# A two-tile ring for the whole products, and the direct sum moved to the middle of the step

## The chip, the cores and the metric

The kernel runs on one core of one Trainium2 chip. The time is the device time of one execution in microseconds (us); three runs before the change gave 1119.18, 1120.65 and 1121.29 us, so the median is 1120.65 us. One of these executions was profiled.

The engines are called PE (TensorE, matrix multiplications; PEld is its weight load), DVE (VectorE), ACT (ScalarE), POOL (GpSimd) and SP (SyncE, here used only to start DMAs). Each has its own instruction stream; they meet only at semaphores.

## The reference

A recommendation tower. For each of 1024 samples, 32 embedding rows of 32 numbers are looked up and go through a three-layer compressed interaction network (CIN), whose outputs go with 16 dense numbers through a three-layer perceptron:

```python
e = jnp.stack([tbl_0[ids[:, 0]], ..., tbl_31[ids[:, 31]]], axis=1)      # 1024 x 32 fields x 32
for i, (W, b) in enumerate(zip(Ws, bs)):                                # W0, W1: 128 outputs; W2: 1 output
    z = jnp.einsum('bhd,bmd,ohm->bod', h, x, W.reshape(O, H, F))        # h starts as x
    z = jax.nn.relu(z + b[None, :, None])
    if i < n_layers - 1:
        half = O // 2
        h, direct = (z[:, :half, :], z[:, half:, :])
    else:
        direct = z
    directs.append(direct)
out = jnp.sum(jnp.concatenate(directs, axis=1), axis=-1)                # 1024 x 129: 64 + 64 + 1 direct outputs
y = relu(relu([out, dense] @ W_top1 + b_top1) @ W_top2 + b_top2) @ W_top3
```

Everything is float32. The einsum is computed as products of h and x elementwise (DVE), followed by matrix multiplications with W (PE).

## The kernel before

The 1024 x 32 columns (sample, embedding position) are cut into 32 chunks of 1024 columns; `over_chunks` unrolls the first four and the last four chunks and loops over the rest four at a time, so that each engine has a `step(c, u, group)` for chunk c. Steps of an engine follow each other without a barrier.

In step c each engine does this, in this order:

- **DVE** (lines 653 to 681): `products0(c+1)`, two products for layer 0 of the next chunk (each 128 x 2048 numbers, a "pair" of tiles), a small `split_rest16` and `layer2`; the split products A10 and A12 of layer 1; `products1(c)`, the two whole products of layer 1; `product16(c+2)`; A20 and A22; the remainder of A12; A30 and A32; the remainders of A22 and A30; and last `sum_direct(c-1)`, the sum over the embedding positions of the direct outputs.
- **PE** (lines 820 to 845): layer 0 pair 0 of chunk c+1, the split product A32 of chunk c-1, layer 0 pair 1, `layer0_pairs16`, the two whole pairs of layer 1, two small multiplications for layer 2 (`u_ps`), and then the split products A10, A12, A20, A22, A30 of chunk c.
- **ACT** (lines 1050 to 1075): rounds each split product to its upper part (`round_products`, L1007), moves the rolled h into PSUM (`copy_roll`, L1024), and does the biases and relus that empty the PSUM accumulators: `relu1` (L990, L994), `relu0_h` (L973), and at the end of the step `relu0_direct(c+1)` (L980).
- **POOL** (lines 387 to 411): computes the remainder (`lo`, L384) of A32 of chunk c-1, then of A10 and A20 of chunk c, and starts eight indirect gathers (L371) for chunk c+3: six between A32 and A10, two after A20. Each `lo` has a `window`, a semaphore that it waits for without using its data: it says beside which DVE work the instruction shall run.
- **SP** stores the gathered rows to DRAM, and loads them back in the layouts that the products need; it rolls h.

A split product is written to one of four slots of `raw`, rounded into `prod_hi` by ACT, and the remainder raw - hi goes into `prod_lo` (three slots). A10 and A30 share raw slot 0, A12 and A32 slot 1, A20 has slot 2, A22 slot 3. PE multiplies hi x w_hi, lo x w_hi and hi x w_lo.

A whole product is used by PE as it is. There are four in a chunk's step. They have three places: `prod` slot 0, `prod` slot 1 and, for the second of layer 0, `raw` slot 3, which is also that of A22 (lines 189 and 190):

```python
pairs0 = prod[:, 0, :, :], raw[:, RAW_SLOT[A22], :, :]
pairs1 = prod[:, 0, :, :], prod[:, 1, :, :]
```

So A22 waits until PE has used the second layer 0 pair of chunk c+1 (line 603), and the second layer 1 product waits only for that of the chunk before (line 645). `prod_ready` counts whole products made, `prod_used` those that PE has multiplied; `first0(c)` and `first1(c)` are the numbers of a chunk's first product of each layer.

Of the kernel before, what the change touches and what calls it, by code (L numbers as in the profile page):

```python
# [125 lines left out]

def build_tower(nc, gather_ids, row_base, table, w0, w0_swapped, w1_whole, w1_split, w2, b0, b1, b2,
                dense_t, wt1a, wt1b, bt1, wt2, bt2, wt3, out):  # L130
    with ExitStack() as ctx:
# [55 lines left out]
        x_base1 = raw[:, RAW_SLOT[A20], 0, :]  # L187

        pairs0 = prod[:, 0, :, :], raw[:, RAW_SLOT[A22], :, :]
        pairs1 = prod[:, 0, :, :], prod[:, 1, :, :]  # L190
# [149 lines left out]
        def _(pool):  # L340
# [46 lines left out]
            def step(c, u, group):  # L387
# [3 lines left out]
                if not_first(c) and pool_makes_last_lo(c - 1 if isinstance(c, int) else c):  # L391
                    if not_first(c, 2):
                        lo(c - 1, A32, direct_summed, c - 1, lo32_ready)
                    else:
                        lo(c - 1, A32, lo_ready, lo_count(c - 1, A30), lo32_ready)
# [121 lines left out]
        def _(dve):  # L517
# [29 lines left out]
            def products0(c, u, group):  # L547
# [16 lines left out]
                for k in range(1 if is_first(c) else 0, PAIRS0):  # L564
                    for b in range(k * PAIR, (k + 1) * PAIR):
                        dve.wait_ge(x_roll_loaded[s][b], (c - s + 2) * 8)
                    if k == 0:
                        wait(dve, prod_used, first0(c) - 1)
                    elif not_first(c, 2):
                        dve.wait_ge(lo_ready, lo_count(c - 2, A22))  # L570
                    elif not_first(c):
                        dve.wait_ge(prod_used, PAIRS0)
                    whole(pairs0[k], twice(base), x_roll[:, s, k * PAIR:(k + 1) * PAIR, :])
# [8 lines left out]
            def split_product(c, u, r):  # L582
# [19 lines left out]
                if r == A22 and not is_last(c):  # L602
                    dve.wait_ge(prod_used, first0(c + 1) + PAIRS0)
# [632 lines left out]
```

## Time and profile before

| | us |
|---|---|
| median of three runs | 1120.65 |
| the profiled execution, whole | 1120.65 |
| its span in the trace | 1118.9 |
| PE busy | 1074.6 (96%) |
| DVE busy | 1057.9 (95%) |
| POOL busy | 859.1 (77%) |
| ACT busy | 721.9 (65%) |

The span begins with the first instruction and ends with the last; 1.75 us of the execution lie around it. PE and DVE are both busy almost throughout, so busy time alone does not tell which of them sets the pace; it has to be read from who waits for whom in a step. The granted TensorE clock is 0.989 of full over the span.

### The profile page before, as it was taken

Reading aid. Unit: us, or ns where it says so; the run is one execution under the profiler, and the core shown is the slowest. Engines: PE = TensorE matmul, PEld = TensorE weight load, DVE = VectorE, ACT = ScalarE, POOL = GpSimd, SP = SyncE. Lnnn points to the kernel's source line nnn. Section 1 sums busy time; section 2 is a strip of 40 time slices with the busy share of each in tenths; the row PEclk is TensorE's granted clock in tenths of the full one; section 3 lists DMA queues with packets and bytes.
Section 4 is the critical chain, followed back from the end, with each engine's and each line's share of the span. In section 5 each row is a group of like instructions: output and inputs, shape, how many; then the busy total and the mean of one; then the engine's idle time right before and its main releaser. Section 6 shows DMA issues by size and latency. Waiting matters only on the chain.

```text
span 1118.9 us, 12243 instructions
## 1 busy us (share of the span) xinstructions
PE 1074.6 (96%) x3690; PEld 686.3 (61%) x3690; DVE 1057.9 (95%) x580; ACT 721.9 (65%) x613; POOL 859.1 (77%) x372
## 2 busy tenths in 40 slices
PE   3889999999999999999999999999999999999897
PEld 1356666666666666666666666666666666666565
DVE  1699999999999999999999999999999999999983
ACT  0267767666776766677666667766666777666655
POOL 6677888988888898888889888888988887854230
PEclk9889999999999999999999999999999999999999
DMA  6755544455554445555443555544446555443300
GB/s 185 222 179 162 157 126 144 142 172 178 150 170 122 143 139 169 177 154 168 128 140 134 168 177 154 167 140 136 133 161 177 168 153 148 132 137 114 97 1 0
DMA packets 73577, 162.98 MB, mean 146 GB/s; under 512 B 14785, under 2 KB 39874, under 8 KB 73554
## 3 DMA queue, kind: packets, MB, share of 16 engines
q1 hardware_dynamic: 53026, 148.09, 42.5%
q10 hardware_dynamic: 12336, 10.39, 2.9%
q0 software_dynamic: 8192, 4.21, 2.4%
q8 instruction: 11, 0.18, 0.1%
q14 instruction: 12, 0.10, 0.0%
HBM read 95.52 MB, written 8.39 MB: 93 GB/s over the span
## 4 chain that ended last, share of the span: by engine, by line
DVE 28%; PE 24%; issue 17%; DMA 16%; POOL 8%; ACT 3%; SPq 2%; ACTq 1%; DVEq 0%; POOLq 0%
PE z_ps L747 23%; DVE raw L604 11%; DVE prod L537 8%; DVE prod_lo L611 6%; DMA gathered<-in_table,rows_sb 6%; DMA x_part<-x_dram 5%; POOL gathered L371 5%; DMA x_dram<-gathered 3%; POOL prod_lo L384 3%; DMA x_roll<-x_dram 1%; ACT prod_hi L1007 1%; SPq L452 1%; DVE raw L537 1%; DVE raw L544 1%; SPq L427 1%
## 5 line engine op out<-in xcount | busy, mean ns | idle before, releaser
L384 POOL TENSOR_TENSOR prod_lo<-raw,prod_hi 128x2048 fp32r<-128x2048 f32 x94 | 433.1, 4607 | 143.2 <-DVE prod_lo L611 75.4
L371 POOL DMA_INDIRECT gathered<-in_table,rows_sb x256 | 421.2, 1645 | 69.7 <-issue 64.1
L1007 ACT CAST prod_hi<-raw 128x2048 fp32r<-128x2048 f32 x192 | 366.7, 1910 | 155.2 <-DVE raw L604 127.0
L604 DVE TENSOR_TENSOR raw<-mlp_ps,x_roll 128x2048 f32<-128x2048 f32 x192 | 430.2, 2281 | 3.0 <-ACT mlp_ps L1024 3.0
L747 PE MATMUL z_ps<-prod,w_sb 128*128 128x512 f32 x768 | 344.0, 598 | 6.5 <-DVE prod L537 6.5
L747 PE MATMUL z_ps<-prod_hi,w_hi 128*128 128x512 f32 x776 | 265.5, 422 | 10.6 <-POOL prod_lo L384 9.9
L611 DVE TENSOR_TENSOR prod_lo<-raw,prod_hi 128x2048 fp32r<-128x2048 f32 x98 | 250.6, 2582 | 0.5 <-issue 0.4
L747 PEld LDWEIGHTS z_ps<-prod,w_sb 128*128 128x128 f32 x768 | 146.9, 191 | 169.1 <-issue 163.1
L747 PE MATMUL z_ps<-prod_hi,w_lo 128*128 128x512 f32 x776 | 245.4, 396 | 0.0
L747 PE MATMUL z_ps<-prod_lo,w_hi 128*128 128x512 f32 x776 | 245.3, 396 | 0.0
L747 PEld LDWEIGHTS z_ps<-prod_hi,w_hi 128*128 128x128 f32 x776 | 144.3, 189 | 68.2 <-POOL prod_lo L384 20.5
L747 PEld LDWEIGHTS z_ps<-prod_lo,w_hi 128*128 128x128 f32 x776 | 146.3, 188 | 35.5
L747 PEld LDWEIGHTS z_ps<-prod_hi,w_lo 128*128 128x128 f32 x776 | 146.2, 188 | 35.6
L1024 ACT COPY mlp_ps<-h_roll 128x1024 f32<-128x1024 f32 x96 | 97.5, 1016 | 102.5 <-DVE raw L537 99.7
L537 DVE TENSOR_TENSOR prod<-h_roll,x_roll 128x2048 f32<-128x2048 f32 x64 | 143.6, 2285 | 0.7 <-PE z_ps L747 0.7
L747 PE MATMUL z_ps<-raw,w_sb 128*128 128x512 f32 x256 | 116.9, 600 | 3.1 <-DVE raw L537 3.1
L747 PEld LDWEIGHTS z_ps<-raw,w_sb 128*128 128x128 f32 x256 | 49.0, 192 | 54.1 <-issue 47.5
L980 ACT ACTIVATE direct<-z_ps,b_sb 64x1024 f32<-64x1024 f32 x32 | 35.8, 1117 | 68.1 <-DVE top_a L627 68.1
L973 ACT ACTIVATE h_roll<-z_ps,b_sb 64x1024 f32<-64x1024 f32 x64 | 71.1, 1110 | 9.2 <-PE z_ps L747 7.6
L537 DVE TENSOR_TENSOR prod<-mlp_ps,x_roll 128x2048 f32<-128x2048 f32 x30 | 68.3, 2276 | 1.0 <-DMA x_roll<-x_dram 1.0
L537 DVE TENSOR_TENSOR raw<-mlp_ps,x_roll 128x2048 f32<-128x2048 f32 x30 | 68.3, 2277 | 0.6 <-DMA x_roll<-x_dram 0.6
L990 ACT ACTIVATE h<-z_ps,b_sb 64x512 f32<-64x512 f32 x64 | 43.7, 683 | 4.2 <-PE z_ps L747 2.7
(75 smaller groups left out, 408.5 us busy)
## 6 DMA issues: line engine op xcount, KB each, us to landing
x_roll<-x_dram SPq DMA_DIRECT2D x128, 512.0 KB, 5.5
x_base<-x_dram SPq DMA_DIRECT2D x31, 512.0 KB, 3.7
h_roll<-h_roll SPq DMA_DIRECT2D x32, 448.0 KB, 3.5
h_roll<-h_roll SPq DMA_DIRECT2D x32, 384.0 KB, 4.4
h_roll<-h_roll SPq DMA_DIRECT2D x32, 320.0 KB, 4.9
x_dram<-gathered SPq DMA_DIRECT2D x64, 128.0 KB, 1.7
twice<-raw ACTq DMA_DIRECT2D x128, 64.0 KB, 2.1
h_roll<-h_roll SPq DMA_DIRECT2D x32, 192.0 KB, 5.0
```

What stands on the lines that cost most here:

```text
L371: nc.gpsimd.indirect_dma_start(gathered[:, u, g * DIM:(g + 1) * DIM], None, table, bass.IndirectOffsetOnAxis(ap=rows_sb[:, col:col + 1], a ...
L384: nc.gpsimd.tensor_tensor(prod_lo[:, LO_SLOT[r], :, :], raw[:, RAW_SLOT[r], :, :], prod_hi[:, HI_SLOT[r], :, :], ALU.subtract).then_inc(re ...
L427: sp.dma_start(to, gathered[:, u, :]).then_inc(x_stored[u % 2], 16)
L537: nc.vector.tensor_tensor(to, in0, in1, ALU.mult).then_inc(prod_ready, 1)
L604: nc.vector.tensor_tensor(raw[:, RAW_SLOT[r], :, :], twice(mlp_ps[:, :]), x_roll[:, s, k:k + PAIR, :], ALU.mult).then_inc(raw_ready, 1)
L611: nc.vector.tensor_tensor(prod_lo[:, LO_SLOT[r], :, :], raw[:, RAW_SLOT[r], :, :], prod_hi[:, HI_SLOT[r], :, :], ALU.subtract).then_inc(lo ...
L747: return nc.tensor.matmul(*args, **kw)
L973: nc.scalar.activation(h_roll[half * HID:(half + 1) * HID, 0, :], z0_ps[0:HID, :], ACT.Relu, bias=b0_sb[0:HID, :]).then_inc(h1_ready, 1)
L980: nc.scalar.activation(direct[0:HID, s, :], z0_ps[HID:P, :], ACT.Relu, bias=b0_sb[HID:P, :]).then_inc(direct0_ready, 1)
L990: nc.scalar.activation(h2[half * HID:(half + 1) * HID, :], z1_of(c)[0:HID, half * BANK:(half + 1) * BANK], ACT.Relu, bias=b1_sb[0:HID, :]) ...
L1007: nc.scalar.copy(prod_hi[:, HI_SLOT[r], :, :], raw[:, RAW_SLOT[r], :, :]).then_inc(hi_ready, 1)
L1024: nc.scalar.copy(mlp_ps[:, :], h_roll[:, a, :]).then_inc(roll_copied[a - 1], 1)
```

## The change

- The whole products get a ring of two: product n lies in `prod` slot n mod 2 (`slot0`, `slot1`), whatever its layer, and each waits until product n-2 has been used (`prod_used` at n-1). Raw slot 3 holds only A22 (and, at the start, the base of chunk 1, which moves there from slot 2). The waits that went with the shared slot go.
- `sum_direct(c-1)` on DVE moves from the end of the step to right behind `products1(c)`.
- `relu0_direct(c+1)` on ACT moves from the end of the step to behind the rounding of A22.
- On POOL five gathers stand ahead of the remainder of A10, one between those of A10 and A20, two behind. The window of A10 is now `direct_summed` at c (the moved sum), in place of `raw16_ready` at c+3; that of A32 is the remainder of A30 on DVE, in place of `direct_summed`.

```diff
+def slot0(c, u):
+    return first0(c if isinstance(c, int) else u + UNROLL) % RING
+def slot1(c, u):
+    return first1(c if isinstance(c, int) else u + UNROLL) % RING
...
-        x_base1 = raw[:, RAW_SLOT[A20], 0, :]
-        pairs0 = prod[:, 0, :, :], raw[:, RAW_SLOT[A22], :, :]
-        pairs1 = prod[:, 0, :, :], prod[:, 1, :, :]
+        x_base1 = raw[:, RAW_SLOT[A22], 0, :]
... POOL step
-                    if not_first(c, 2):
-                        lo(c - 1, A32, direct_summed, c - 1, lo32_ready)
-                    else:
-                        lo(c - 1, A32, lo_ready, lo_count(c - 1, A30), lo32_ready)
+                    lo(c - 1, A32, lo_ready, lo_count(c - 1, A30), lo32_ready)
...
-                    gather(*after, range(0, 6))
-                if not isinstance(c, int) or c + 2 < CHUNKS:
-                    lo(c, A10, raw16_ready, c + 3, lo10_ready)
+                    gather(*after, range(0, 5))
+                if is_first(c):
+                    lo(c, A10, prod_ready, first1(c) + WHOLE1, lo10_ready)
                 else:
-                    lo(c, A10, prod_ready, first1(c) + WHOLE1, lo10_ready)
+                    lo(c, A10, direct_summed, c, lo10_ready)
+                if more:
+                    gather(*after, range(5, 6))
                 lo(c, A20, lo_ready, lo_count(c, A12), lo20_ready)
... DVE
+            def whole(n, slot, in0, in1):
+                wait(dve, prod_used, n - RING + 1)
+                nc.vector.tensor_tensor(prod[:, slot % RING, :, :], in0, in1, ALU.mult).then_inc(prod_ready, 1)
... products0
-                    if k == 0:
-                        wait(dve, prod_used, first0(c) - 1)
-                    elif not_first(c, 2):
-                        dve.wait_ge(lo_ready, lo_count(c - 2, A22))
-                    elif not_first(c):
-                        dve.wait_ge(prod_used, PAIRS0)
... split_product
-                if r == A22 and not is_last(c):
-                    dve.wait_ge(prod_used, first0(c + 1) + PAIRS0)
... products1
-                    if k == 0:
-                        dve.wait_ge(prod_used, first1(c) - 1)
-                    elif not_first(c):
-                        dve.wait_ge(prod_used, first1(c) - 2 if not is_last(c) else first1(c))
... DVE step
                 if not_first(c):
                     products1(c, u)
+                    sum_direct(*later(c, u, group, -1))
...
-                if not_first(c):
-                    sum_direct(*later(c, u, group, -1))
... ACT step
                 round_products(c, A22)
+                if not is_last(c):
+                    relu0_direct(c + 1, u + 1)
...
                 copy_late(c, u, group)
-                if not is_last(c):
-                    relu0_direct(c + 1, u + 1)
```

DVE from A10 to the end of a step, with the semaphores that each instruction waits for. L604 is a split product, L611 a remainder, L627 the direct sum; `prod<-h_roll` are the whole products of layer 1. Before:

```order
L604 TENSOR_TENSOR raw<-mlp_ps,x_roll 128x2048 [waits lo32_ready,roll_copied1]
L537 TENSOR_TENSOR prod<-h_roll,x_roll 128x2048 [waits prod_used,h1_ready]
L537 TENSOR_TENSOR prod<-h_roll,x_roll 128x2048 [waits prod_used]
L544 TENSOR_TENSOR raw<-gathered,x_part 128x256 [waits twice16_ready,x_part16_loaded,gather_done1]
L604 TENSOR_TENSOR raw<-mlp_ps,x_roll 128x2048 [waits lo20_ready,roll_copied2]
L604 TENSOR_TENSOR raw<-mlp_ps,x_roll 128x2048 [waits prod_used,lo_ready,roll_copied2]
L611 TENSOR_TENSOR prod_lo<-raw,prod_hi 128x2048 [waits split_used,hi_ready]
L604 TENSOR_TENSOR raw<-mlp_ps,x_roll 128x2048 [waits lo10_ready,roll_copied3]
L604 TENSOR_TENSOR raw<-mlp_ps,x_roll 128x2048 [waits lo_ready,roll_copied3]
L611 TENSOR_TENSOR prod_lo<-raw,prod_hi 128x2048 [waits split_used,hi_ready] x2
L627 TENSOR_REDUCE top_a<-direct 128x4x8 [waits direct1_ready,direct0_ready]
```

The same piece of the changed kernel (its whole products are at L545, `product16` at L552):

```order
L604 TENSOR_TENSOR raw<-mlp_ps,x_roll 128x2048 [waits lo32_ready,roll_copied1]
L545 TENSOR_TENSOR prod<-h_roll,x_roll 128x2048 [waits prod_used,h1_ready]
L545 TENSOR_TENSOR prod<-h_roll,x_roll 128x2048 [waits prod_used]
L627 TENSOR_REDUCE top_a<-direct 128x4x8 [waits direct1_ready,direct0_ready]
L552 TENSOR_TENSOR raw<-gathered,x_part 128x256 [waits twice16_ready,x_part16_loaded,gather_done1]
L604 TENSOR_TENSOR raw<-mlp_ps,x_roll 128x2048 [waits lo20_ready,roll_copied2]
L604 TENSOR_TENSOR raw<-mlp_ps,x_roll 128x2048 [waits lo_ready,roll_copied2]
L611 TENSOR_TENSOR prod_lo<-raw,prod_hi 128x2048 [waits split_used,hi_ready]
L604 TENSOR_TENSOR raw<-mlp_ps,x_roll 128x2048 [waits lo10_ready,roll_copied3]
L604 TENSOR_TENSOR raw<-mlp_ps,x_roll 128x2048 [waits lo_ready,roll_copied3]
L611 TENSOR_TENSOR prod_lo<-raw,prod_hi 128x2048 [waits split_used,hi_ready] x2
```

The sum has moved up by eight instructions, and A22 has lost its wait for `prod_used`. The second `prod<-h_roll` waits for `prod_used` in both, but for another count: before for product 4c+1, which PE used a step earlier; now for 4c+3, the second layer 0 pair of chunk c+1, which PE takes in this step.

POOL in the loop, from the remainder of A32 (L384, L392 in the changed kernel) to the last gathers of the step (L371, L379). Before:

```order
L384 TENSOR_TENSOR prod_lo<-raw,prod_hi 128x2048 [waits direct_summed,split_used,hi_ready]
L303 ISA
L371 DMA gathered<-in_table,rows_sb 128x32 [waits late_copied,rows_made,ids_loaded]
L371 DMA gathered<-in_table,rows_sb 128x32 x5
L303 ISA
L384 TENSOR_TENSOR prod_lo<-raw,prod_hi 128x2048 [waits raw16_ready,split_used,hi_ready]
L303 ISA
L384 TENSOR_TENSOR prod_lo<-raw,prod_hi 128x2048 [waits lo_ready,split_used,hi_ready]
```

And in the changed kernel:

```order
L392 TENSOR_TENSOR prod_lo<-raw,prod_hi 128x2048 [waits lo_ready,split_used,hi_ready]
L311 ISA
L379 DMA gathered<-in_table,rows_sb 128x32 [waits late_copied,rows_made,ids_loaded]
L379 DMA gathered<-in_table,rows_sb 128x32 x4
L311 ISA
L392 TENSOR_TENSOR prod_lo<-raw,prod_hi 128x2048 [waits direct_summed,split_used,hi_ready]
L311 ISA
L379 DMA gathered<-in_table,rows_sb 128x32 [waits late_copied,rows_made,ids_loaded]
L311 ISA
L392 TENSOR_TENSOR prod_lo<-raw,prod_hi 128x2048 [waits lo_ready,split_used,hi_ready]
```

One gather has moved between the remainders of A10 and A20, and two windows have changed. PE's own order is the same.

## Rows read from the trace of the kernel before

**Rows 1.** Busy time by engine in three stretches: middle, start, end; columns in first line.
```profile
core 0: us, PE busy (x) PEld busy (x) DVE busy (x) ACT busy (x) POOL busy (x), PEclk, DMA share, GB/s
108.63:985.90 877.27, 870.48 (x3020) 558.51 (x3019) 875.22 (x467) 594.34 (x492) 744.65 (x310) 1.00 0.50 153
```
**Rows 2.** DVE's order of time, one step: start, length, line, what, count.
```profile
541.49 4.48 DVE L537 TENSOR_TENSOR prod<-h_roll,x_roll 128x2048 f32<-128x2048 f32 x2
545.89 0.42 DVE L544 TENSOR_TENSOR raw<-gathered,x_part 128x256 f32<-128x256 f32 x1
546.23 4.49 DVE L604 TENSOR_TENSOR raw<-mlp_ps,x_roll 128x2048 f32<-128x2048 f32 x2
550.62 2.92 DVE L611 TENSOR_TENSOR prod_lo<-raw,prod_hi 128x2048 fp32r<-128x2048 f32 x1
553.46 4.48 DVE L604 TENSOR_TENSOR raw<-mlp_ps,x_roll 128x2048 f32<-128x2048 f32 x2
557.86 4.84 DVE L611 TENSOR_TENSOR prod_lo<-raw,prod_hi 128x2048 fp32r<-128x2048 f32 x2
562.63 1.21 DVE L627 TENSOR_REDUCE top_a<-direct 128x1024 f32 x1
563.76 2.28 DVE L537 TENSOR_TENSOR prod<-mlp_ps,x_roll 128x2048 f32<-128x2048 f32 x1
...
568.26 0.90 DVE L579 TENSOR_TENSOR hi_lo<-twice,hi_lo 64x512 fp32r<-64x512 f32 x1
569.20 0.42 DVE L620 TENSOR_TENSOR h2x<-u_ps,x_late 128x256 f32<-128x256 f32 x1
569.54 4.48 DVE L604 TENSOR_TENSOR raw<-mlp_ps,x_roll 128x2048 f32<-128x2048 f32 x2
```
**Rows 3.** POOL's order of time in the same step.
```profile
541.53 3.07 POOL L371 DMA_INDIRECT gathered<-in_table,rows_sb  x1 [0.30 <-issue]
544.90 1.90 POOL L371 DMA_INDIRECT gathered<-in_table,rows_sb  x1 [0.30 <-issue]
546.81 4.57 POOL L384 TENSOR_TENSOR prod_lo<-raw,prod_hi 128x2048 fp32r<-128x2048 f32 x1
553.71 4.64 POOL L384 TENSOR_TENSOR prod_lo<-raw,prod_hi 128x2048 fp32r<-128x2048 f32 x1 [2.33 <-DVE prod_lo L611]
558.51 2.83 POOL L371 DMA_INDIRECT gathered<-in_table,rows_sb  x1 [0.15 <-issue]
561.64 1.89 POOL L371 DMA_INDIRECT gathered<-in_table,rows_sb  x1 [0.30 <-issue]
...
572.81 0.95 POOL L371 DMA_INDIRECT gathered<-in_table,rows_sb  x1 [0.30 <-issue]
```
**Rows 4.** PE's order of time, from one layer 0 to the next.
```profile
540.50 3.59 PE L747 MATMUL z_ps<-raw,w_sb 128*128 128x512 f32 x8
...
558.40 0.74 PE L747 MATMUL z_ps<-prod_hi,w_hi 128*128 128x512 f32 x2 [0.52 <-POOL prod_lo L384]
...
566.91 3.60 PE L747 MATMUL z_ps<-prod,w_sb 128*128 128x512 f32 x8
...
573.14 3.59 PE L747 MATMUL z_ps<-raw,w_sb 128*128 128x512 f32 x8
```
**Rows 5.** Early, PE: the first layer 0 pairs of chunks 1 and 2.
```profile
43.57 5.37 PE L747 MATMUL z_ps<-prod,w_sb 128*128 128x512 f32 x8 [1.93 <-DVE prod L537]
48.78 3.60 PE L747 MATMUL z_ps<-raw,w_sb 128*128 128x512 f32 x8
...
86.02 3.59 PE L747 MATMUL z_ps<-raw,w_sb 128*128 128x512 f32 x8
```
**Rows 6.** DVE, layer 1 products of chunks 0, 1 and 30.
```profile
49.05 4.49 DVE L537 TENSOR_TENSOR prod<-h_roll,x_roll 128x2048 f32<-128x2048 f32 x2 [0.72 <-PE z_ps L747]
...
86.34 4.49 DVE L537 TENSOR_TENSOR prod<-h_roll,x_roll 128x2048 f32<-128x2048 f32 x2
...
1028.18 4.49 DVE L537 TENSOR_TENSOR prod<-h_roll,x_roll 128x2048 f32<-128x2048 f32 x2
```
**Rows 7.** ACT in the same step, relus of layers 1 and 0.
```profile
541.42 1.39 ACT L990 ACTIVATE h<-z_ps,b_sb 64x512 f32<-64x512 f32 x2
542.84 1.11 ACT L994 ACTIVATE direct<-z_ps,b_sb 64x1024 f32<-64x1024 f32 x1
...
563.87 1.12 ACT L980 ACTIVATE direct<-z_ps,b_sb 64x1024 f32<-64x1024 f32 x1 [2.21 <-DVE top_a L627]
```

More of the change, by code:

```diff
@@ L124, in lo_count @@
     return sum(LO_PER_CHUNK + (0 if pool_makes_last_lo(k) else LO_EXTRA) for k in range(c)) + LO_ORDER[r]
+assert UNROLL % RING == 0
 def build_tower(nc, gather_ids, row_base, table, w0, w0_swapped, w1_whole, w1_split, w2, b0, b1, b2,
@@ L533, in twice @@
                 return ap.unsqueeze(1).to_broadcast([P, PAIR, CHUNK])
-            def whole(to, in0, in1):
-                nc.vector.tensor_tensor(to, in0, in1, ALU.mult).then_inc(prod_ready, 1)
+            def whole(n, slot, in0, in1):
+                wait(dve, prod_used, n - RING + 1)
+                nc.vector.tensor_tensor(prod[:, slot % RING, :, :], in0, in1, ALU.mult).then_inc(prod_ready, 1)
             def product16(c, u, group):
@@ L566, in products0 @@
                         dve.wait_ge(x_roll_loaded[s][b], (c - s + 2) * 8)
-                    if k == 0:
-                        wait(dve, prod_used, first0(c) - 1)
-                    elif not_first(c, 2):
-                        dve.wait_ge(lo_ready, lo_count(c - 2, A22))
-                    elif not_first(c):
-                        dve.wait_ge(prod_used, PAIRS0)
-                    whole(pairs0[k], twice(base), x_roll[:, s, k * PAIR:(k + 1) * PAIR, :])
+                    whole(first0(c) + k, slot0(c, u) + k, twice(base), x_roll[:, s, k * PAIR:(k + 1) * PAIR, :])
             def split_rest16(c):
@@ L593, in split_product @@
                     dve.wait_ge(w1_ready, 1)
-                    if r == A20:
+                    if r == A22:
                         dve.wait_ge(prod_ready, first0(c + 1) + PAIRS0)
@@ L641, in products1 @@
                 for k in range(PAIRS0):
-                    if k == 0:
-                        dve.wait_ge(prod_used, first1(c) - 1)
-                    elif not_first(c):
-                        dve.wait_ge(prod_used, first1(c) - 2 if not is_last(c) else first1(c))
-                    whole(pairs1[k], twice(h_roll[:, 0, :]),
+                    whole(first1(c) + k, slot1(c, u) + k, twice(h_roll[:, 0, :]),
                           x_roll[:, u % 2, k * PAIR:(k + 1) * PAIR, :])
@@ L754, in over_banks, with whole @@
                 return last
-            def whole(ps, n, pair, weights, start=False, stop=False):
+            def whole(ps, n, slot, weights, start=False, stop=False):
                 first = isinstance(n, int) and n == 0
                 pe.wait_ge(first_tile_ready if first else prod_ready, 1 if first else n + 1)
-                over_banks(ps, weights[:, 0, :], pair[:, 0, :], start=start)
+                over_banks(ps, weights[:, 0, :], prod[:, slot % RING, 0, :], start=start)
                 if first:
                     pe.wait_ge(prod_ready, 1)
-                return over_banks(ps, weights[:, 1, :], pair[:, 1, :], stop=stop).then_inc(prod_used, 1)
+                return over_banks(ps, weights[:, 1, :], prod[:, slot % RING, 1, :], stop=stop).then_inc(prod_used, 1)
             def split(ps, c, r, stop=False):
@@ L787, in layer0 @@
                     wait(pe, direct0_ready, c)
-                whole(z0_ps, first0(c) + k, pairs0[k], w0_sb[:, k * PAIR:(k + 1) * PAIR, :], start=k == 0)
+                whole(z0_ps, first0(c) + k, slot0(c, u) + k, w0_sb[:, k * PAIR:(k + 1) * PAIR, :], start=k == 0)
             def layer1(c, u, k):
-                whole(z1_of(c), first1(c) + k, pairs1[k], w1_sb[:, k * PAIR:(k + 1) * PAIR, :], start=k == 0)
+                whole(z1_of(c), first1(c) + k, slot1(c, u) + k, w1_sb[:, k * PAIR:(k + 1) * PAIR, :], start=k == 0)
             def layer0_pairs16(c):
```

## The prediction, made before the changed kernel ran

> **What bounds the kernel now.** I read the busy times by stretch first [rows 1]. In the middle stretch, 27 steps in 877.27 us, that is 32.49 us a step, DVE is busy 875.22 us and PE 870.48 us. Both are full. So the change can give almost nothing: PE idles 6.8 us there in all, and a step cannot become shorter than PE's work, (870.48 / 27) = 32.24 us.
>
> Next I read one step in order of time, engine by engine. DVE runs without a gap [rows 2]: DVE sets the pace now. PE waits once a step, 0.52 us in this one, for POOL's remainder of A20 [rows 3, 4]: it ends at 553.71 + 4.64 = 558.35, and PE starts A20 at 558.40. So PE is tied to DVE through POOL, with hardly any play. What the other way ties DVE to PE must be the question, since the change makes a new tie of that kind.
>
> Then the port. A gather that POOL starts while nothing disturbs it takes 0.95 us. The one at 541.53 took 3.07, that at 558.51 took 2.83 [rows 3]. Beside them DVE was in instructions with two inputs from SBUF (L537 from h_roll, L611). Each gather ends about 0.9 us behind the end of the DVE instruction that ran when it started: 543.69 + 0.9 for the first. The other way round, the remainder of A12 on DVE took 2.92 us [rows 2], and ended 2.16 us behind POOL's remainder of A10 (546.81 + 4.57 = 551.38); two of its kind at 557.86 took 4.84, held up until 558.35. So DVE's two-input instructions and POOL's work exclude each other, a whole instruction at a time. The page "SBUF — State Buffer" of the Trainium skill (section "Who interferes with whom") says of POOL instructions that read SBUF just this, and the trace agrees (2.92 us). It also infers that a tensor_tensor doesn't hold up the descriptors of a gather, which need only the write side; here the trace disagrees (2.83 and 3.07 against 0.95). That rule returns as a rival below.
>
> **The loop that the change closes.** With a ring of two, the second layer 1 product of chunk c on DVE waits until PE has used the second layer 0 pair of chunk c+1, taken by PE in the same step. Before, that use was asked for only by A22, some 5 us later (546.23 + 2.2 against 543.69 [rows 2]). In rows 4 PE is done with this pair at 540.50 + 3.59 = 544.09, which is 0.4 us *after* DVE started the second product (541.49 + 2.20 = 543.69; the two start 2.20 apart). So the new wait is not covered even at today's phase. And it closes a loop: that product, call its start S; A12's remainder on DVE; A20's remainder on POOL; A20, A22, A30, layer 0 pair 0, A32, layer 0 pair 1 on PE; the next S. The step can't be shorter than this loop.
>
> PE's part: from 558.40 to 573.14 + 3.59 = 576.73 is 18.33 us [rows 4], with no wait inside. The handover back to DVE costs 0.11 us: PE ended at 43.57 + 5.37 = 48.94, and DVE, waiting for it, began at 49.05 [rows 5, 6]. With the 0.05 from POOL to PE that makes 18.49.
>
> DVE's and POOL's part, from S, by the new order:
> - second product 2.20, then the direct sum, whose successor starts 1.13 behind it (562.63 to 563.76), product16 0.34, A20 and A22 4.39 [rows 2]. A12's remainder is up at S + 8.06.
> - The sum ends at S + 3.41; POOL starts 0.17 behind a release (553.54 to 553.71 [rows 2, 3]); product16, with two SBUF inputs, may hold it until S + 3.75. I take 3.65, and the remainder of A10 ends at S + 3.65 + 4.57 = 8.22.
> - DVE's remainder of A12, held up since 8.06, takes over at 8.22 and ends at about 10.5. POOL's moved gather starts inside it. The same thing stands in rows 2 and 3 at 558.35: remainder ends, DVE takes over, the gather ends at 558.51 + 2.83 = 561.34, 2.99 us later. So the gather ends at S + 11.21. The remainder of A20, released at 10.67, starts only then and ends at S + 11.22 + 4.64 = 15.86.
>
> Loop: 15.86 + 18.49 = **34.35 us** against 32.49, or 1.86 more a step.
>
> Where the sum of 1.2 us comes from, term by term: before, the same stretch to the end of A20's remainder was 558.35 - 543.69 = 14.66. Off come 0.48 of the block that A12's remainder suffered (2.92 us, now 10.50 - 8.06 = 2.44); on come 1.13 for the direct sum, which stood behind this stretch, and 0.55 for the gather (11.22 instead of 10.67).
>
> **Other loops.** DVE alone: from S, A30 and A32 from 10.4 to 14.8, A22's remainder held until 15.86 and done at 18.06, A30's at 20.26; layer 0 products 4.50 (563.76 to 568.26). Meanwhile POOL's last two gathers are held up as at 558.51 and 561.64 [rows 3], so A32's remainder starts near 21.2, no longer with the products, and holds the small split_rest16 until 25.8: that and layer2 end near 26.8, A10 and A12 4.39, first product 2.20: 33.4. It would be 0.9 above today's step, and hides in 34.35. The earlier relu0_direct (it sat idle 2.21 us for the sum and runs at 563.87 [rows 7]) helps nobody: PE needs it at 566.91 [rows 4]. I count 0. ACT's relu1 (1.39 + 1.11 from 541.42 [rows 7]) starts 0.9 behind A32's use and ends before PE is through with the second pair and pairs16; 0 too. The slot freed by A22's lost wait gains 0, since DVE doesn't wait there now.
>
> **The sum.** Chunks 1 to 28 have gathers: 28 x 1.86 = 52.1. Step 29 has none, so its loop is 0.55 shorter: 33.80, +1.3. At the start, the second product of chunk 0 must wait for PE's pair at 48.78 + 3.60 = 52.38, instead of starting at 51.25: +1.2. PE was done with chunk 2's pair at 86.02 + 3.59 = 89.61, while DVE's second product of chunk 1 began at 88.54: another +1.2 [rows 5, 6]. After chunk 30 (1028.18 [rows 6]) DVE has the same work in another order; I count 0, bounds -1 and +1.5. Total 56, on the execution of 1120.65, which is also the median: **1177 us**, +5%.
>
> Bounds of the unseen costs. The gather: 0 (it slips in before the remainder) to 0.55, and if product16 also holds the start to S + 3.92, 0.82 together. The ring's wait itself is sure to bind only if the rest of the loop stays over 32.49: see the third rival. If PE, idling some 2 us a step, or DVE, idling 0.9, have their instructions less disturbed, it is at most the 0.16 left on A12's remainder (2.44 against 2.28). The forecast's own range is 1168 to 1188.
>
> **Rivals.**
> 1. The gather isn't held up by DVE. For: by the order of arrival POOL could be first by 0.1 us. Against: 558.51. Then the remainder of A20 starts at S + 10.67, the loop is 33.80, and 29 x 1.31 + 2.4 = 40: **1161 us**. Chance 0.18. By the rule of the Trainium skill quoted above (a tensor_tensor doesn't stop descriptors) just this case would come out; its two contradicting rows are why it has no more.
> 2. More slows it than the loop: the x_roll loads, issued after A30 and A32, have 7.6 us to the layer 0 product instead of 8.1, and A32's late remainder pushes DVE's own loop of 33.4 up. If DVE's loop reaches 35, by loads landing 1.6 us late, 1120.65 + 28 x 2.5 + 4 = **1195 us**. Against: 1.6 us is more than the half us that the change takes away. Chance 0.1.
> 3. Not slower. The mechanism: DVE's stretch S to the end of A20's remainder must be at most 32.49 - 18.49 = 14.0 us; from there on the ring's wait is covered by PE running early. It is 14.66 now and would be 14.0 with the block off A12's remainder alone; so it needs the direct sum not to lengthen it (1.13) and the gather to be free. For it: DVE loses its blocks (0.64 a step), and PE's idle 6.8 us could come back: **1114 us**. Against: the sum is in front of A20 by the code. Chance 0.05 for faster and 0.03 for no change. If only half the lengthening came, 28 x 0.8, it would be 1143, slower still (0.04).
>
> **Chances.** Forecast 0.60, rivals 0.18, 0.10, 0.08, 0.04. A measurement of this kernel tells 0.2% from no change, 2.2 us. Slower 0.92, same 0.03, faster 0.05. The range takes in rival 1 and the upper bound, from 1152 to 1191.
>
> **What would show it.** In the changed profile: a step of 34.3 us; DVE idle before `prod<-h_roll`, released by PE, some 0.9 us a step (26 us in all), where it is 0.7 us in the whole execution now; PE idle for POOL's remainder at A20, about 2 us a step instead of 0.5; one more gather of nearly 3 us between two remainders; A12's remainder near 2.4 us instead of 2.9; split_rest16 near 2 us instead of 0.9; no idle time of ACT before relu0_direct. Wrong, if DVE doesn't wait for PE: then the step is DVE's sum, 33.4 or less. If the gather is 0.95 us long, rival 1 holds.

## The result and the profile after

| | before | changed |
|---|---|---|
| median, us | 1120.93 (4 runs, 1119.18 to 1121.29) | 1176.62 (4 runs, 1174.98 to 1177.8) |
| profiled execution, us | 1120.65 | 1174.36 |
| its span, us | 1118.9 | 1172.6 |
| PE busy, us | 1074.6 (96%) | 1082.9 (92%) |
| DVE busy, us | 1057.9 (95%) | 1085.5 (93%) |

The change makes the kernel slower by 5.0%: the ratio is 1.0499, with a 95% interval from 1.048 to 1.0519. The forecast was 1177 us.

Who waits for whom, over the whole span (engine, line, what it waited for: us in all, times, longest):

```profile
PE z_ps L742 <- POOL prod_lo L392: 53.2, 32, 3.9
DVE prod L545 <- PE z_ps L742: 31.6, 32, 2.5
```

Both were small before: PE's wait was 0.52 us in the step of [rows 4], and the only wait of DVE's whole products for PE was that of 0.72 us in [rows 6]. Now each occurs once a step. PE waits for POOL's remainder, and DVE waits for PE. That is the sign of a loop through three engines. DVE's order of time in one step, from one second layer 1 product to the next, answers to [rows 2] (`...` stands for lines left out):

```profile
604.35 2.28 DVE L545 TENSOR_TENSOR prod<-h_roll,x_roll 128x2048 f32<-128x2048 f32 x1
607.63 2.29 DVE L545 TENSOR_TENSOR prod<-h_roll,x_roll 128x2048 f32<-128x2048 f32 x1 [1.00 <-PE z_ps L742]
609.84 1.21 DVE L627 TENSOR_REDUCE top_a<-direct 128x1024 f32 x1
610.97 0.41 DVE L552 TENSOR_TENSOR raw<-gathered,x_part 128x256 f32<-128x256 f32 x1
611.30 4.48 DVE L604 TENSOR_TENSOR raw<-mlp_ps,x_roll 128x2048 f32<-128x2048 f32 x2
615.70 2.28 DVE L611 TENSOR_TENSOR prod_lo<-raw,prod_hi 128x2048 fp32r<-128x2048 f32 x1
617.90 4.48 DVE L604 TENSOR_TENSOR raw<-mlp_ps,x_roll 128x2048 f32<-128x2048 f32 x2
622.30 5.50 DVE L611 TENSOR_TENSOR prod_lo<-raw,prod_hi 128x2048 fp32r<-128x2048 f32 x2
...
632.24 1.76 DVE L581 TENSOR_TENSOR hi_lo<-twice,hi_lo 64x512 fp32r<-64x512 f32 x1
...
641.88 2.29 DVE L545 TENSOR_TENSOR prod<-h_roll,x_roll 128x2048 f32<-128x2048 f32 x1 [0.83 <-PE z_ps L742]
```

The step is 641.88 - 607.63 = 34.25 us; before it was 32.49 on average. POOL in the same step, which answers to [rows 3]:

```profile
611.23 4.58 POOL L392 TENSOR_TENSOR prod_lo<-raw,prod_hi 128x2048 fp32r<-128x2048 f32 x1 [3.78 <-DVE top_a L627]
615.95 2.86 POOL L379 DMA_INDIRECT gathered<-in_table,rows_sb  x1 [0.15 <-issue]
618.84 4.61 POOL L392 TENSOR_TENSOR prod_lo<-raw,prod_hi 128x2048 fp32r<-128x2048 f32 x1
```

Between the two remainders stands the moved gather with 2.86 us. And PE, which answers to [rows 4]:

```profile
623.50 0.74 PE L742 MATMUL z_ps<-prod_hi,w_hi 128*128 128x512 f32 x2 [1.78 <-POOL prod_lo L392]
...
638.25 3.59 PE L742 MATMUL z_ps<-prod,w_sb 128*128 128x512 f32 x8
```

POOL's remainder of A20 ends at 618.84 + 4.61 = 623.45, PE starts A20 at 623.50 and is done with the layer 0 pair at 638.25 + 3.59 = 641.84; DVE starts at 641.88. Apart from the two handovers, of 0.05 and 0.04 us, the chain closes with no gap. With S = 607.63 the legs of the loop can be set beside the forecast:

| leg, us | forecast | measured |
|---|---|---|
| S to A12's remainder on DVE | 8.06 | 8.07 |
| its end | 10.50 | 10.35 |
| end of the gather | 11.21 | 11.18 |
| end of A20's remainder on POOL | 15.86 | 15.82 |
| PE, A20 to the end of the pair | 18.33 | 18.34 |
| the handovers, both | 0.16 | 0.09 |
| loop | 34.35 | 34.25 |

The chain of work that ended last shows the same in time order in most of the steps (start, length, what): POOL's remainder, then 15 to 18 us of PE.

```profile
962.77 4.61 POOL prod_lo L392
967.42 18.35 PE z_ps L742 x64
997.00 4.63 POOL prod_lo L392
1001.67 18.34 PE z_ps L742 x64
```

Of the 28 steps with gathers, 27 take 34.22 to 34.25 us. One takes 35.79. There the granted TensorE clock (the column `PEclk`) stood at 0.50 of full, that is at the level of 1.2 GHz, from 727.8 to 731.2 us. PE had just waited 1.79 us for the remainder of A20. It waits 1.75 to 1.80 us there in 22 of the 28 steps, and only this one was followed by a lower clock. Two matmuls then took 1.06 us instead of 0.63, and DVE waited 2.53 us for PE instead of some 0.9:

```profile
726.23 0.73 PE L742 MATMUL z_ps<-prod_hi,w_hi 128*128 128x512 f32 x2 [1.79 <-POOL prod_lo L392]
...
728.54 1.06 PE L742 MATMUL z_ps<-prod_lo,w_hi 128*128 128x512 f32 x2
...
746.15 2.29 DVE L545 TENSOR_TENSOR prod<-h_roll,x_roll 128x2048 f32<-128x2048 f32 x1 [2.53 <-PE z_ps L742]
```

```profile
728.00:731.00 3.00, 3.00 (x8) 2.35 (x8) 3.00 (x3) 0.82 (x2) 2.69 (x2) 0.50 0.81 319
```

(The second fence has the columns of [rows 1].) In the loop, time that PE loses is time that the step loses: 1.55 us here.

### The profile page after: what moved, and what is told of

It is laid out like the page before. It is cut to its first block, busy times and chain, and to the rows that moved or that the text cites. A ratio compares the mean times of both kernels' runs of the same rounds, so it can differ in the third digit from the quotient of the medians.

```text
span 1172.6 us, 12278 instructions
## 1 busy us (share of the span) xinstructions
PE 1082.9 (92%) x3690; PEld 683.0 (58%) x3690; DVE 1085.5 (93%) x580; ACT 721.5 (62%) x613; POOL 884.4 (75%) x372
## 4 chain that ended last, share of the span: by engine, by line
PE 41%; issue 18%; POOL 17%; DVE 12%; ACT 9%; DMA 2%; POOLq 1%; DVEq 1%; ACTq 0%; SPq 0%
PE z_ps L742 41%; POOL prod_lo L392 12%; POOL gathered L379 5%; DVE raw L604 5%; ACT prod_hi L1002 4%; DVE top_a L627 3%; DVE prod L545 2%; ACT mlp_ps L1019 2%; ACT direct L989 1%; DVE prod_lo L611 1%; ACT h L985 1%; DMA x_roll<-x_dram 1%; DMA gathered<-in_table,rows_sb 1%; DVE hi_lo L581 0%; POOLq L311 0%
## 5 line engine op out<-in xcount | busy, mean ns | idle before, releaser
L392 POOL TENSOR_TENSOR prod_lo<-raw,prod_hi 128x2048 fp32r<-128x2048 f32 x94 | 432.3, 4599 | 178.7 <-DVE top_a L627 146.9
L379 POOL DMA_INDIRECT gathered<-in_table,rows_sb x256 | 448.0, 1750 | 65.8 <-issue 62.4
L742 PE MATMUL z_ps<-prod,w_sb 128*128 128x512 f32 x1024 | 460.2, 598 | 7.6 <-DVE prod L545 7.6
L604 DVE TENSOR_TENSOR raw<-mlp_ps,x_roll 128x2048 f32<-128x2048 f32 x192 | 429.9, 2280 | 0.1
L742 PEld LDWEIGHTS z_ps<-prod,w_sb 128*128 128x128 f32 x1024 | 195.7, 191 | 221.1 <-issue 207.8
L611 DVE TENSOR_TENSOR prod_lo<-raw,prod_hi 128x2048 fp32r<-128x2048 f32 x98 | 251.3, 2591 | 0.0
L742 PEld LDWEIGHTS z_ps<-prod_hi,w_hi 128*128 128x128 f32 x776 | 141.5, 189 | 127.2 <-POOL prod_lo L392 78.5
L545 DVE TENSOR_TENSOR prod<-h_roll,x_roll 128x2048 f32<-128x2048 f32 x64 | 146.2, 2286 | 31.6 <-PE z_ps L742 31.6
L545 DVE TENSOR_TENSOR prod<-mlp_ps,x_roll 128x2048 f32<-128x2048 f32 x60 | 134.4, 2276 | 0.6 <-issue 0.6
L581 DVE TENSOR_TENSOR hi_lo<-twice,hi_lo 64x512 fp32r<-64x512 f32 x32 | 47.8, 1495 | 1.2 <-ACT hi_lo L1043 0.2
L627 DVE TENSOR_REDUCE top_a<-direct 128x1024 f32 (+1 forms) x32 | 38.7, 1211 | 0.0
L1043 ACT CAST hi_lo<-twice 128x512 fp32r<-128x512 f32 x32 | 19.6, 614 | 26.7 <-DMA twice<-raw 26.7
```

What stands on the lines that cost most here:

```text
L379: nc.gpsimd.indirect_dma_start(gathered[:, u, g * DIM:(g + 1) * DIM], None, table, bass.IndirectOffsetOnAxis(ap=rows_sb[:, col:col + 1], a ...
L392: nc.gpsimd.tensor_tensor(prod_lo[:, LO_SLOT[r], :, :], raw[:, RAW_SLOT[r], :, :], prod_hi[:, HI_SLOT[r], :, :], ALU.subtract).then_inc(re ...
L545: nc.vector.tensor_tensor(prod[:, slot % RING, :, :], in0, in1, ALU.mult).then_inc(prod_ready, 1)
L581: nc.vector.tensor_tensor(hi_lo16[rows, :], twice16[rows, :], hi_lo16[rows, :], ALU.subtract).then_inc(lo16_ready, 1)
L604: nc.vector.tensor_tensor(raw[:, RAW_SLOT[r], :, :], twice(mlp_ps[:, :]), x_roll[:, s, k:k + PAIR, :], ALU.mult).then_inc(raw_ready, 1)
L611: nc.vector.tensor_tensor(prod_lo[:, LO_SLOT[r], :, :], raw[:, RAW_SLOT[r], :, :], prod_hi[:, HI_SLOT[r], :, :], ALU.subtract).then_inc(lo ...
```

## The experiments

The loop theory says: the ring's wait ties DVE to PE in the same step, and the step is then the length of the loop, whatever the busy times are. Each experiment takes out one part of it. The kernel before was run beside each group: median 1119.38 us beside the first four, 1119.98 us beside the next four, 1119.52 us beside the last two.

**All but the ring.** Against the changed kernel (the old waits of the layer 0 products and the old place of the base of chunk 1 come back too):

```diff
-                wait(dve, prod_used, n - RING + 1)
...
+        pairs0 = prod[:, 0, :, :], raw[:, RAW_SLOT[A22], :, :]
+        pairs1 = prod[:, 0, :, :], prod[:, 1, :, :]
...
+                if r == A22 and not is_last(c):
+                    dve.wait_ge(prod_used, first0(c + 1) + PAIRS0)
```

> All of the change but the ring: the whole products keep their three places and the old waits; the direct sum, relu0_direct, the gathers and the windows stand as in the changed kernel. Loop theory: PE's use of layer 0's second pair is asked for only at A22, 5.9 us behind the start of the second layer 1 product, so the loop of 34.25 us shrinks to 28.4 and no longer binds; what is left is DVE's own row of work with its hold-ups by POOL, 34.25 less the 0.83 to 1.0 us that DVE idles a step, 33.35. Time 1120.9 + 28 x 0.86 = about 1145 us, DVE never idle for PE. Rival, that the moved order alone makes the 56 us (sum and gather ahead of A20's remainder, PE waiting for it): about 1176 us, PE still idle 1.8 us a step at A20.

Measured: 1140.74 us, ratio 1.0198 (1.0172 to 1.0224). DVE:

```profile
585.50 4.48 DVE L536 TENSOR_TENSOR prod<-h_roll,x_roll 128x2048 f32<-128x2048 f32 x2
...
602.36 5.53 DVE L610 TENSOR_TENSOR prod_lo<-raw,prod_hi 128x2048 fp32r<-128x2048 f32 x2
...
612.32 1.78 DVE L578 TENSOR_TENSOR hi_lo<-twice,hi_lo 64x512 fp32r<-64x512 f32 x1
...
618.86 4.48 DVE L536 TENSOR_TENSOR prod<-h_roll,x_roll 128x2048 f32<-128x2048 f32 x2
```

This step is 33.36 us (33.35 expected), but it is one of the longest: the 28 steps with gathers take 33.14 to 33.36 us, 33.25 on average. DVE never idles for PE in them. The moved order alone costs 21 us of the 56, by hold-ups of DVE: 5.53 us for two remainders where [rows 2] has 4.84, and 1.78 for split_rest16 instead of 0.90. The time is 4 us less than expected. Some 3 us of that are the shorter steps, and from the second product of chunk 30 on this kernel takes 85.97 us where the kernel before takes 88.5; that end is told below.

**The ring alone.** Against the changed kernel; the order of ACT and POOL and the windows go back likewise:

```diff
                     products1(c, u)
-                    sum_direct(*later(c, u, group, -1))
...
                     split_rest(c, A32)
+                if not_first(c):
+                    sum_direct(*later(c, u, group, -1))
...
-                    gather(*after, range(0, 5))
+                    gather(*after, range(0, 6))
```

> The ring of two alone; order of DVE, ACT and POOL and the windows as before the change. Loop theory: 14.66 us from the second product to the end of A20's remainder, as before, and 18.43 for PE and the two handovers make a loop of 33.1 us against 32.49. Time 1120.9 + 28 x 0.6 + 2.4 = about 1140 us, with DVE idle for PE before the second layer 1 product, some 0.5 us a step. Rival, that the ring's wait is covered at the old phase and only the moved order makes it bind: 1121 to 1124 us. Second rival, that the ring makes nearly all: 1165 us or more.

Measured: 1138.34 us, ratio 1.0169 (1.0141 to 1.0197). DVE's second layer 1 products:

```profile
585.56 2.29 DVE L546 TENSOR_TENSOR prod<-h_roll,x_roll 128x2048 f32<-128x2048 f32 x1 [0.57 <-PE z_ps L744]
...
618.64 2.29 DVE L546 TENSOR_TENSOR prod<-h_roll,x_roll 128x2048 f32<-128x2048 f32 x1 [0.56 <-PE z_ps L744]
```

The step is 33.08 us against 33.1 expected, with the expected half us of waiting. The ring costs 19 us by itself: its wait is not covered even with all else as before. Alone the two parts make 19 and 21 us, together 56: the loop adds up its legs, and a longer leg is hidden as long as the loop is shorter than DVE's own row of work.

**The sixth gather back in front of A10's remainder.**

```diff
-                    gather(*after, range(0, 5))
+                    gather(*after, range(0, 6))
...
-                if more:
-                    gather(*after, range(5, 6))
```

> The changed kernel with its sixth gather back in front of the remainder of A10, nothing else. Loop theory with the gather held up by DVE: A20's remainder then starts 0.17 us behind the end of A12's, S + 10.52 instead of S + 11.21, the loop is 33.58 instead of 34.25, time 1176.6 - 28 x 0.67 = about 1158 us. Rival, that the gather's place is of no account since PE waits for something else: 1176 us. Second rival, that the sixth gather, held up itself, delays the remainder of A10 and by it that of A12: 1165 us or more.

Measured: 1154.24 us, ratio 1.0314 (1.0291 to 1.0336).

```profile
596.91 2.29 DVE L543 TENSOR_TENSOR prod<-h_roll,x_roll 128x2048 f32<-128x2048 f32 x1 [1.00 <-PE z_ps L740]
...
630.48 2.29 DVE L543 TENSOR_TENSOR prod<-h_roll,x_roll 128x2048 f32<-128x2048 f32 x1 [0.84 <-PE z_ps L740]
```

The step is 33.57 us (33.58 expected), 0.68 less than in the changed kernel. One gather in that place costs 20 us.

**The direct sum behind A12's remainder.** The window of A10 goes back to product16 in every chunk, in chunk 0 too:

```diff
                     products1(c, u)
-                    sum_direct(*later(c, u, group, -1))
...
                 split_rest(c, A12)
+                if not_first(c):
+                    sum_direct(*later(c, u, group, -1))
...
-                    lo(c, A10, direct_summed, c, lo10_ready)
+                    lo(c, A10, raw16_ready, c + 3, lo10_ready)
```

> The changed kernel with the direct sum behind the remainder of A12 instead of behind products1, and the window of A10 again at product16; ring, relu0_direct and gathers as in the changed kernel. Loop theory: the sum leaves the loop (-1.13 us), A12's remainder is held up by 0.36 again, so the loop is S + 10.35 + 4.64 + 18.43 = 33.4 us, time 1176.6 - 28 x 0.82 = about 1153 us. Rival, that DVE's own row of work (33.4 with its hold-ups) is as long already: 1153 us as well but with DVE idle for PE near 0. Third, that the place of the sum is of no account: 1176 us.

Measured: 1144.45 us, ratio 1.0226 (1.02 to 1.0252).

```profile
591.36 2.29 DVE L545 TENSOR_TENSOR prod<-h_roll,x_roll 128x2048 f32<-128x2048 f32 x1 [0.67 <-PE z_ps L743]
...
624.77 2.29 DVE L545 TENSOR_TENSOR prod<-h_roll,x_roll 128x2048 f32<-128x2048 f32 x1 [0.73 <-PE z_ps L743]
```

The step is 33.41 us (33.4 expected), and DVE still idles for PE, so it is the loop that sets it and not DVE's own row. But the time is 8.5 us below the expected 1153, so something outside the steps was wrong in my account. In this kernel the second product of chunk 1 starts at 90.14 us, in the changed one at 94.10, which led to the next experiment. Of the rest, 1.4 us are a shorter end and 1.55 the stretch at half clock, which this run doesn't have.

**The window of the first chunk.** The start of the changed kernel, DVE first, then POOL:

```profile
59.59 4.69 DVE L552 TENSOR_TENSOR raw<-gathered,x_part 128x256 f32<-128x256 f32 x1
```

```profile
59.49 4.50 POOL L392 TENSOR_TENSOR prod_lo<-raw,prod_hi 128x2048 fp32r<-128x2048 f32 x1 [13.55 <-ACT prod_hi L1002]
```

product16 takes 0.42 us elsewhere [rows 2] and 4.69 here: POOL's remainder began 0.1 us ahead of it, since in chunk 0 its window opens with the whole products, not with product16.

```diff
                 if is_first(c):
-                    lo(c, A10, prod_ready, first1(c) + WHOLE1, lo10_ready)
+                    lo(c, A10, raw16_ready, c + 3, lo10_ready)
```

> The changed kernel with the window of A10's remainder in chunk 0 again at product16 (raw16_ready), so that it can't start just ahead of it. The changed kernel's start is 5.6 us late by the second layer 1 product of chunk 1 where I had 2.4: product16 of chunk 0 took 4.69 us, held by that remainder. If that is the missing term, some 4 us of DVE's delay go, of which the loop through PE's A20 keeps a part, and the time falls by 3 to 4 us to about 1173 us. Rival, that the start is set by PE's or the DMAs' work all the same: 1176.6 us.

Measured: 1169.02 us, ratio 1.0438 (1.0418 to 1.0458), 4.7 us below the next experiment, which ran beside it.

```profile
59.62 0.41 DVE L552 TENSOR_TENSOR raw<-gathered,x_part 128x256 f32<-128x256 f32 x1
...
90.82 2.29 DVE L545 TENSOR_TENSOR prod<-h_roll,x_roll 128x2048 f32<-128x2048 f32 x1 [0.97 <-PE z_ps L742]
126.59 2.29 DVE L545 TENSOR_TENSOR prod<-h_roll,x_roll 128x2048 f32<-128x2048 f32 x1 [2.51 <-PE z_ps L742]
```

product16 is short again and chunk 1's product starts 3.3 us earlier. The other runs agree: from the second product of chunk 0 to that of chunk 1 it is 41.2 us in the three kernels with the ring and the changed window (41.25, 41.21, 41.20), and 37.8 to 38.0 in the three with the ring and the window at product16 (37.93, 37.84, 37.95). The profiled execution is the slowest of the five, at 1174.33 us: three of its steps take 35.8 us (the last row ends one), with DVE waiting 2.35 to 2.51 us for PE instead of 1. In each of them the granted clock stood at half for 3.4 us, from 106.9, 281.0 and 898.8 us on. The first of them (columns as in [rows 1]):

```profile
107.00:110.00 3.00, 3.00 (x8) 2.32 (x8) 3.00 (x2) 2.33 (x3) 2.69 (x2) 0.50 0.98 344
```

The changed kernel's profile has one such step. So the gain is read from the medians and from the start, and not from the two profiled executions as a whole. Why the clock fell in some steps and not in others, no run shows.

**relu0_direct back at the end of ACT's step.**

```diff
                 round_products(c, A22)
-                if not is_last(c):
-                    relu0_direct(c + 1, u + 1)
...
                 copy_late(c, u, group)
+                if not is_last(c):
+                    relu0_direct(c + 1, u + 1)
```

> The changed kernel with relu0_direct back at the end of ACT's step. The sum it waits for is done early there, so it waits no more; PE wants its result only at the next layer 0. No change: 1176.6 us. Rival, that its place pays in the changed kernel: some 0.5 us a step or more, 1190 us.

Measured: 1173.7 us, ratio 1.0478 (1.0456 to 1.05). The interval overlaps that of the changed kernel (1.048 to 1.0519), and the step is unchanged (34.24 us). From the second product of chunk 30 to the end it takes 84.7 us, as in the changed kernel. The place of relu0_direct is of no account, in the steps or at the end.

**The gather's place alone, in the kernel before.**

```diff
-                    gather(*after, range(0, 6))
+                    gather(*after, range(0, 5))
...
+                if more:
+                    gather(*after, range(5, 6))
```

> The kernel before with one edit: its sixth gather between the remainders of A10 and A20. No ring, so PE's loop doesn't bind; but the gather, held up by DVE's remainder of A12, starts A20's remainder some 0.7 us later against DVE, and DVE's remainder of A22 is then held up by about 1.2 us instead of 0.3, while A12's is held up 0.3 less. Step +0.5 us, time 1119 + 28 x 0.5 = about 1133 us. Rival, that the gather costs only through the ring's loop: 1119 us. Second rival, that it is issued in 0.95 us beside a two-input instruction of DVE: 1111 to 1115 us, since A10's remainder starts earlier.

Measured: 1130.09 us, ratio 1.0084 (1.0059 to 1.0108). DVE:

```profile
588.39 2.56 DVE L613 TENSOR_TENSOR prod_lo<-raw,prod_hi 128x2048 fp32r<-128x2048 f32 x1
...
595.27 5.54 DVE L613 TENSOR_TENSOR prod_lo<-raw,prod_hi 128x2048 fp32r<-128x2048 f32 x2
```

Against [rows 2] the first is 0.36 shorter and the two others are 0.70 longer; 28 times the difference of 0.34 is 9.5 us, and 10.1 were measured. I had 14, with a hold-up sized too large. So even with no loop a gather there costs DVE time.

**A version that is faster than the kernel before.** [rows 2] show split_rest16 at 0.90 us, held up by the end of POOL's remainder. Its neighbour layer2 has one input in PSUM and one in SBUF.

```diff
-                    split_rest16(c + 1)
                 if not_first(c, 2):
                     layer2(*later(c, u, group, -2))
+                if not is_last(c):
+                    split_rest16(c + 1)
```

> The kernel before with DVE's split_rest16 and layer2 in exchanged order. split_rest16 has two SBUF inputs and takes 0.90 us instead of 0.69, held up by the end of A32's remainder on POOL; layer2 reads PSUM and one SBUF tile, and would fill that time. If DVE's row of work sets the step, it loses 0.2 us: 28 x 0.2 = 5 us, down to PE's own work at the least (6 us), about 1114 us against 1119. Rival, PE already sets the pace or the saving reappears as a hold-up elsewhere: 1119 us. Worse: 1122 us, if PE misses the result for its small multiplication.

Measured: 1113.97 us, ratio 0.9952 (0.9936 to 0.9968).

```profile
596.19 0.41 DVE L620 TENSOR_TENSOR h2x<-u_ps,x_late 128x256 f32<-128x256 f32 x1
596.63 0.69 DVE L579 TENSOR_TENSOR hi_lo<-twice,hi_lo 64x512 fp32r<-64x512 f32 x1
```

split_rest16 takes 0.69 us, and the hold-up is gone. The gain is small, 0.5%, but the whole interval of the ratio lies below 1. Between 150 and 950 us PE is now busier than DVE (columns as in [rows 1]); before, the same stretch had 793.83 and 798.14:

```profile
150.00:950.00 800.00, 797.71 (x2775) 512.64 (x2774) 796.35 (x427) 546.21 (x453) 669.06 (x283) 1.00 0.51 155
```

PE sets the pace now: it idles 2.3 us in these 800, so a shorter row of DVE can give hardly more in the steps.

The second part of a faster version comes from the end. From the second product of chunk 30 to the end of the span, the kernel before took 1118.9 - 1030.38 = 88.5 us and the changed one, where it starts at 1087.85, 1172.6 - 1087.85 = 84.7. In the kernel before, ACT and then DVE at the last step:

```profile
1052.09 1.12 ACT L980 ACTIVATE direct<-z_ps,b_sb 64x1024 f32<-64x1024 f32 x1 [4.45 <-DVE top_a L627]
```

```profile
1054.29 4.49 DVE L604 TENSOR_TENSOR raw<-mlp_ps,x_roll 128x2048 f32<-128x2048 f32 x2 [1.57 <-ACT mlp_ps L1024]
```

relu0_direct waits for the sum at the end of DVE's step, the copy that DVE needs next stands behind it on ACT, and no layer 0 products are left on DVE that would cover it. In the step from chunk 30 to chunk 31 that makes 1.7 of the 3.8 us (30.51 us before, 28.81 in the changed kernel).

The other 2.1 us are TensorE's clock. Ahead of the last whole products PE waits for DVE, 4.59 us in the kernel before and 2.43 in the changed one:

```profile
1061.12 9.26 PE L747 MATMUL z_ps<-prod,w_sb 128*128 128x512 f32 x16 [4.59 <-DVE prod L537]
```

```profile
1116.89 8.79 PE L742 MATMUL z_ps<-prod,w_sb 128*128 128x512 f32 x16 [2.43 <-DVE prod L545]
```

At full clock 16 such matmuls take 7.03 us. In both kernels the granted clock falls to half around this wait, from 1058.6 to 1065.5 us before and from 1116.9 to 1120.3 after: 0.5 us of difference. The kernel before has another stretch at half clock, from 1099.6 to 1103.0, in which the perceptron's matmuls into `mlp_ps` took 0.63 us each; in the changed kernel the same ones took 0.39 (at 1154.79 and behind). That is 1.6 us more.

```diff
                     products1(c, u)
+                    if isinstance(c, int) and c >= CHUNKS - 2:
+                        sum_direct(*later(c, u, group, -1))
...
                 round_products(c, A22)
+                if isinstance(c, int) and c == CHUNKS - 2:
+                    relu0_direct(c + 1, u + 1)
```

> The exchange of split_rest16 and layer2, and for the last two chunks alone the moved direct sum and relu0_direct of the change. In the kernel before, DVE waits 1.57 us for a copy by ACT in the last step, which stands behind relu0_direct, and that waited 4.45 us for the direct sum; in the changed kernel neither wait is there, and its end is 3.8 us shorter. If those waits are the cause, 1.5 to 3.8 us below the exchange alone: 1110 to 1112.5 us. Rival, the end is shorter in the changed kernel for another reason (its last steps run with PE less behind): 1114 us.

> The exchange of split_rest16 and layer2 in the kernel before once more, beside the version that also moves the last two sums, on the same chip: 1114 us, 0.5% below the kernel before.

Measured side by side: 1111.06 us, ratio 0.994 (0.9919 to 0.9961), with both; 1115.2 us, ratio 0.9969 (0.9954 to 0.9983), with the exchange alone. The move at the end gains 4.1 us by the medians, though the intervals overlap; since relu0_direct's place gave nothing above, it is likely the sum's, which was not run alone. The wait is gone; DVE at that place:

```profile
1045.83 0.41 DVE L634 TENSOR_REDUCE z_sum<-z_sb 128x8 f32<-128x256 f32 x1
1046.16 0.41 DVE L620 TENSOR_TENSOR h2x<-u_ps,x_late 128x256 f32<-128x256 f32 x1
1046.49 4.47 DVE L604 TENSOR_TENSOR raw<-mlp_ps,x_roll 128x2048 f32<-128x2048 f32 x2
```

The wait accounts for 1.57 of it; the last whole products start 1.9 us earlier than with the exchange alone (1050.88 against 1052.80). The rest is the clock again. PE multiplies these products, with the exchange alone and with both:

```profile
1055.23 9.55 PE L748 MATMUL z_ps<-prod,w_sb 128*128 128x512 f32 x16 [4.29 <-DVE prod L537]
```

```profile
1053.31 7.11 PE L750 MATMUL z_ps<-prod,w_sb 128*128 128x512 f32 x16 [2.30 <-DVE prod L537]
```

With the exchange alone the clock fell to half within PE's wait of 4.29 us and stayed there from 1053.3 to 1060.2 us; with both it stayed full through the wait of 2.30 us. That makes 2.4 us of difference. The wait of 2.43 us in the changed kernel did end in half clock, so the shorter wait doesn't make sure of it; and in the first run of the exchange, around a wait of 4.23 us, the half clock lasted 3.4 us and not 6.9.

## Why the prediction was right, and where it was not

**The loop** was forecast at 34.35 us and measured at 34.25, leg by leg. That it is the cause is shown by four kernels. With the ring alone the step is 33.08 us, with the gather moved back 33.57, with the sum out of the loop 33.41; each was computed from the same legs to within 0.02 us. Without the ring it is 33.25 on average, where DVE's own row gave 33.35.

**The gather's hold-up** (2.99 us from the end of the remainder) was read from the row at 558.51 [rows 3] and came as 618.81 - 615.81 = 3.00. The Trainium skill, page "SBUF — State Buffer", section "Who interferes with whom", tells of a probe in which a tensor_tensor did not stall a DMA, and infers that descriptor generation needs only the write side of the port. If a gather were free in this way, the step would have been that of rival 1, 33.80; in the run it was 34.25, and the gather beside A12's remainder took 2.86 us. The measurement decides: these gathers are held up. Why is open. A gather here also takes its row numbers from the SBUF tile rows_sb, and no run tells that read from the descriptors.

**DVE's own row** was put at 33.4, hidden by 0.9; the run without the ring gives 33.25, and DVE idled 0.81 to 1.02 us a step but for the one at half clock. split_rest16 was to be near 2 us and took 1.40 to 1.77 in the loop.

**Two small terms of the loop** were too long: A12's remainder took 2.28, not 2.44, though it began 0.11 us before POOL's ended (615.70 against 615.81), and the handover from PE to DVE took 0.04, not 0.11. The step without gathers, forecast as 33.80, was 1087.85 - 1054.28 = 33.57. The 29 steps between the second products of chunks 1 and 30 (94.10 to 1087.85) came out longer by 51.9 us, where I had 53.4. But 1.55 of the 51.9 are the stretch at half clock, which the forecast had no term for; the loop itself added 50.4.

**The start was wrong.** I took 2.4 us from two waits of the ring; the second product of chunk 1 came 94.10 - 88.54 = 5.6 us later. The step that failed is "at the start ... +1.2, another +1.2": I had not looked at what the changed window of chunk 0 does to product16. It held it 4.3 us, and the experiment with that window gives 3 to 5 us back. With the window at product16 the ring adds 0.65 us between the second products of chunks 0 and 1 (37.93 against 37.28), where I had 1.2.

**The end was wrong too,** outside my bounds of -1 to +1.5: it became 3.8 us shorter. "DVE has the same work in another order; I count 0" overlooked the 1.57 us that DVE waited for ACT, and the time that PE spends at half clock around its wait for DVE, which makes more than half of the 3.8. So the moved sum does help somebody, in the last step; that relu0_direct helps nobody holds (the end takes 84.7 us with it in either place). The errors at the start (+3.2), at the end (-3.8), in the loop (-3.0) and the missing term for the clock (+1.5) nearly cancel: 53.7 us by the profiled executions, 55.7 by the medians, 56 forecast. The time was right to 0.4 us by more luck than the terms deserve.

**The rivals.** Rival 1 falls by the row at 615.95 (2.86 us, not 0.95) and by the moved gather. Rival 2 (loads) does not appear: DVE has no wait for x_roll behind 100 us. The third (not slower) would have needed a stretch of 14.0 us; it was 15.82. With it falls the case of half the lengthening (0.8 us a step, 1143 us): the steps grew by 1.75.

## What to carry to other kernels

When a buffer is taken from a ring, look for the loop that the new wait closes: add the legs from the waiting instruction through the other engines back to it, with the durations of the trace, and compare the sum with the step. Busy shares of 95% on two engines don't show it, and the parts of a change can't be priced one by one: 19 and 21 us alone made 56 together. Take the step as the mean over all steps, and look for steps that stand out before one profiled execution is set against another. Prologue and epilogue have their own covers; read what stands ahead of each moved instruction there as well.

## What the runs showed of the hardware

A gather started beside a DVE instruction with two SBUF inputs ended 0.8 us behind the end of that instruction: it took 2.8 to 3.1 us where it began near the start of one of 2.28 us, and 1.9 or 1.2 where less of the DVE instruction was left. Beside split products, which have one input in PSUM, it took 0.94 to 0.96. The other way, a DVE instruction of 0.42 us that began 0.1 us behind POOL's took 4.69. A DVE remainder that began 0.11 us before POOL's ended was not lengthened (2.28 us), which I had not expected; the records of consecutive DVE instructions overlap by 0.08 us, so the true overlap may be next to nothing.

The granted TensorE clock fell to half (1.2 GHz) for 3.4 us in single steps of the changed kernel and its variants, behind PE waits of 1.8 us that mostly had no such effect, and cost 1.55 us a time. Around the wait of 4.3 to 4.6 us near the end it stood at half for 6.9 us, in the kernel before and in the second run of the exchange, and for 3.4 in the first.
